# Second biases of a mixture of experts added per tile of rows by VectorE, with the stream stored by group and shorter runs of weight loads

**Profile.** The page is one execution under the profiler, slowest core; times in us unless marked ns, Lnnn a source line. Parts: engine busy times, 40 slices in busy tenths (PEclk is TensorE's granted clock), DMA queues, the critical chain, the costliest instruction groups (busy, mean ns, idle before and its releaser), DMA issues.

```text
span 718.9 us, 13701 instructions
## 1 busy us (share of the span) xinstructions
PE 563.7 (78%) x4135; PEld 399.1 (56%) x4136; DVE 451.2 (63%) x1194; ACT 309.9 (43%) x645; POOL 263.5 (37%) x275
## 2 busy tenths in 40 slices
PE   4867784698599688998847145789999999999990
PEld 3755143253366455575625143577777777877760
DVE  4698599644676398268696838636555656555550
ACT  2666685275743233335544413034434343434330
POOL 2252533110310146006357273214544454565421
PEclk9879557588799979999859555589999999999996
DMA  8600800000000029806987889802232322222324
GB/s 269 219 1 1 117 1 0 1 0 1 0 1 1 0 33 195 125 1 64 155 120 100 89 136 118 190 17 47 46 46 45 44 44 44 44 44 44 44 31 131
DMA packets 48019, 46.99 MB, mean 65 GB/s; under 512 B 6022, under 2 KB 42090, under 8 KB 47947
## 3 DMA queue, kind: packets, MB, share of 16 engines
q0 software_dynamic: 33216, 31.36, 32.5%
q1 hardware_dynamic: 14763, 15.12, 6.7%
HBM read 49.66 MB, written 11.47 MB: 85 GB/s over the span
## 4 chain that ended last, share of the span: by engine, by line
PE 56%; DVE 20%; ACT 7%; issue 4%; DVEq 4%; DMA 3%; POOL 2%; ACTq 1%; SPq 0%; POOLq 0%
PE ps L2236 15%; PE ps L1770 13%; PE ps L2244 9%; PE ps L2246 5%; PE ps L2021 3%; DVE stats L1172 2%; DVE EWS L1324 2%; PE ps L1957 2%; DVE EWS L1326 2%; DVE EWS L1315 1%; POOL EWS L608 1%; DVE acc L1412 1%; PE ps L2220 1%; DMA split_rows<-EWS 1%; PE ps L1953 1%
## 5 line engine op out<-in xcount | busy, mean ns | idle before, releaser
L2236 PE MATMUL ps<-xT,EWS 128*128 128x128 bf16 x1872 | 159.2, 223 | 5.6 <-DVE xT L1681 4.3
L2236 PEld LDWEIGHTS ps<-xT,EWS 128*128 x1872 | 132.5, 99 | 43.1 <-issue 8.0
L1151 ACT ACTIVATE hid<-ps,expert_b 128x128 f32<-128x128 f32 x312 | 84.6, 382 | 109.7 <-PE ps L2236 109.6
L2244 PE MATMUL ps<-EWS,hid 128*128 x312 | 118.5, 382 | 2.0 <-DVE hid L1700 1.6
L772 POOL DMA_INDIRECT sum_rows<-rows_out,dst_now x39 | 69.9, 1794 | 113.6 <-DVE src_now L1691 79.8
L2246 PE MATMUL ps<-EWS,hid 128*128 x312 | 85.5, 274 | 0.0
L1681 DVE COPY xT<-ps 128x512 bf16<-128x512 bf16 x39 | 16.5, 423 | 78.3 <-PE ps L2220 78.3
L594 POOL TENSOR_SCALAR rstd<-moments 128x4 f32<-128x4 f32 x28 | 11.6, 413 | 119.3 <-DVEq L1176 119.0
L763 POOL DMA_INDIRECT rows_in<-split_rows,src_now x39 | 41.3, 1058 | 33.2 <-DVE src_now L1691 22.6
L1700 DVE TENSOR_TENSOR hid<-hid 128x1024 bf16<-128x1024 f32 x39 | 48.0, 1230 | 3.9 <-issue 1.4
L649 POOL TENSOR_SCALAR EWS<-EWS 128x1024 bf16<-128x1024 f32 x16 | 17.5, 1095 | 83.6 <-ACT EWS L939 75.9
(11 more groups left out here) (275 smaller groups left out, 1120.6 us busy)
## 6 DMA issues: line engine op xcount, KB each, us to landing
EWS<-in_L_ffn_W_dram POOLq DMA_DIRECT2D x64, 256.0 KB, 9.1
res<-in_x_dram SPq DMA_DIRECT2D x4, 512.0 KB, 7.9
res<-EWS POOLq DMA_DIRECT2D x4, 512.0 KB, 9.7
acc<-f2b_s POOLq DMA_DIRECT2D x4, 512.0 KB, 8.0
split_rows<-EWS SPq DMA_DIRECT2D x4, 512.0 KB, 9.0
sum_rows<-res SPq DMA_DIRECT2D x4, 512.0 KB, 4.4
EWS<-in_L_ffn_w_dram SPq DMA_DIRECT2D x1, 1024.0 KB, 9.1
stage_in<-in_L_ffn_w_dram SPq DMA_DIRECT2D x1, 1024.0 KB, 11.2
```

Of the source, the lines that this page charges most:

```text
L1151: last = act.activation(hid[:, v, m * P:(m + 1) * P], bank(2 + 2 * v + m // 4)[:, (m % 4) * P:(m % 4 + 1) * P], ACT.Gelu_apprx_tanh, bias= ...
L2236: last = pe.matmul(dst, lhsT, rhs, start=(n == 0), stop=(n == len(terms) - 1))
L2244: pe.matmul(at, hid16[:, v, 0, m, :], expert_w2_at(EWS, e, m, 2, DC, H, D), start=(m == 0), stop=False)
```

**Old kernel.**

| what | value |
|---|---|
| median of three runs (lowest to highest) | 719.4 us (718.76 to 720.94) |
| the profiled execution's own time | 720.6 us |
| its span | 718.9 us |
| PE, busy share of the span | 563.7 us, 78% |
| DVE | 451.2 us, 63% |
| ACT | 309.9 us, 43% |
| POOL | 263.5 us, 37% |
| PE busy between 482 and 700 us (the loop over tiles) | 211.25 of 218 us, granted clock 1.00 |
| PE busy between 454 and 465 us (end of routing) | 8.08 of 11 us, granted clock 0.50 |
| DMA busy share between 375 and 440 us (tail and start of routing) | 0.88 |

**Reference program.**

```python
x = x + tanh(g_xattn[0]) * cross_attention(layernorm(x), ctx)
x = x + tanh(g_ffn[0])   * quantised_ffn(layernorm(x))
x = x + tanh(g_xattn[1]) * attention_block(layernorm(x), ctx)
n = layernorm(x)                                   # the rows that the experts read
scores = softmax(n @ Wg + bg)
s, idx = top_k(scores, 2);  s = s / (s.sum() + 1e-8)
combine = sum_k s[k] * onehot(idx[k], 8)
moe = sum_e combine[..., e:e+1] * (gelu(n @ W1[e] + b1[e]) @ W2[e] + b2[e])
x = x + tanh(g_ffn[1]) * moe
```

**Change tried.** Four things are changed.

1. TensorE no longer forms `combine @ b2`, ScalarE no longer copies `combine` transposed, and VectorE no longer adds the products to `res`. Instead all second biases are loaded once, broadcast to all partitions, into a buffer that is free by then (`second_bias`, 8 x 256 per partition). In each tile VectorE reads the tile's expert into a register, multiplies that expert's bias by the row weights into `rows_out`, and adds both halves of the product to it.
2. `res` is stored to `sum_rows` group by group, as soon as the group's last normalisation has read it.
3. SyncE no longer waits for its stores before the barrier; GpSimd does that behind it, ahead of the last expert's loads.
4. In the tail GpSimd issues the low halves in runs of 4, 4, 3, 4 and 2 between the inverse roots that VectorE waits for, instead of 9 and 8.

A Gelu of one column at the end of ScalarE's routing work and a later wait of TensorE for the low halves belong to it too.

```diff
+        second_bias = stage_in[:].rearrange("p a n -> p (a n)").rearrange("p (e d) -> p e d", e=E)
 # SyncE
+            sp.wait_ge(su_tern, 2)
+            vec(stage_in[:].rearrange("p a n -> p (a n)"), e2b.rearrange("e d -> (e d)"), in_b2)
...
+            def store_base(b, g):
+                sp.wait_ge(d_n4, GB * b + g + 1)
+                t = TB * b + G * g
+                sp.dma_start(sum_tiles[:, t:t + G, :], res[:, t:t + G, :]).then_inc(base_stored, 16)
             for b in range(B):
                 for g in range(GB):
                     store_split(b, g)
-            sp.wait_ge(d_stored, 16 * GB * B)
+                for g in range(GB):
+                    store_base(b, g)
             stage_end(sp, END_3)
...
-            for n in range(NT // 4):
-                sp.wait_ge(r_b2_in, n + 1)
-                sp.dma_start(sum_tiles[:, 4 * n:4 * n + 4, :], res[:, 4 * n:4 * n + 4, :]).then_inc(base_stored, 16)
 # GpSimd
                         add_bias(y, 1)
-                        load_low(11, EARLY * EBLK)
+                        load_low(11, 15)
+                        d_rsqrt(y, 0, 2)
+                        load_low(15, 19)
+                        d_rsqrt(y, 1, 2)
+                        load_low(19, 22)
+                        d_rsqrt(y, 0, 3)
+                        load_low(22, 26)
+                        d_rsqrt(y, 1, 3)
...
-            load_low(EARLY * EBLK, EARLY * EBLK + LATE)
+            load_low(26, EARLY * EBLK + LATE)
...
+            pool.wait_ge(d_stored, 16 * GB * B)
             load_high(E - 1)
             load_low((E - 1) * EBLK, E * EBLK)
 # ScalarE
-            act.wait_ge(r_cT_psum, 1)
-            for n in range(NT // 4):
-                last = act.activation(combineT[:, 4 * n:4 * n + 4, :].rearrange("e t p -> e (t p)"),
-                                      ps[0:E, 4 + n, :], ACT.Copy)
-            last.then_inc(r_cT, 1)
             negate((E - 1) * EBLK, E * EBLK)
+            act.activation(unread[:], zero_col[:], ACT.Gelu_apprx_tanh)
 # VectorE, take_y
-                dve.wait_ge(m_y_psum, j[0] + 1)
+                e = dve.value_load(tile_expert[0:1, bass.ds(j[0], 1)], min_val=0, max_val=E - 1)
...
-                dve.tensor_scalar(rows_out[:, u, :], y[:, 0:D], w, None, ALU.mult)
-                dve.drain()
-                dve.scalar_tensor_tensor(rows_out[:, u, :], y[:, D:2 * D], w, rows_out[:, u, :], ALU.mult, ALU.add
-                                         ).then_inc(m_y, 1)
+                dve.tensor_scalar(rows_out[:, u, :], second_bias[:, bass.ds(e, 1), :].rearrange("p o d -> p (o d)"),
+                                  w, None, ALU.mult)
+                dve.drain()
+                dve.wait_ge(m_y_psum, j[0] + 1)
+                for part in range(2):
+                    last = dve.scalar_tensor_tensor(rows_out[:, u, :], y[:, part * D:(part + 1) * D], w,
+                                                    rows_out[:, u, :], ALU.mult, ALU.add)
+                    if part == 0:
+                        dve.drain()
+                last.then_inc(m_y, 1)
...
-            for n in range(NT // 4):
-                dve.wait_ge(r_b2, n + 1)
-                for h in range(2):
-                    t = 4 * n + 2 * h
-                    r = res[:, t:t + 2, :].rearrange("p j d -> p (j d)")
-                    last = dve.tensor_tensor(r, bank(B2_BANKS[n] + h), r, ALU.add)
-                last.then_inc(r_b2_in, 1)
 # TensorE
-            (16 transposes of combine, 16 products with e2b_s in four parts, and their waits)
             pe.wait_ge(r_expert, 1)
-            pe.wait_ge(r_b2_in, 4)
-            pe.wait_ge(low_in, 16 * EBLK * E)
             tile_in((0, 0), 0)
             tile_in((1, 1), 0)
+            pe.wait_ge(low_in, 16 * EBLK * E)
             pe.wait_ge(r_packed, 1)
```

More of the change, by code:

```diff
@@ L110, in gated_blocks_kernel @@
         bg_s = keep("bg_s", [P, E])
-        e2b_s = keep("e2b_s", [E, D])
         zero_col = keep("zero_col", [P, 1])
@@ L287, in gated_blocks_kernel @@
         combine = sb5("combine", [P, NT, E])
-        combineT = sb5("combineT", [E, NT, P])
+        unread = sb5("unread", [P, 1])
         strictly_lower = sb5("strictly_lower", [P, P])
@@ L333, in gated_blocks_kernel @@
         in_vec, in_vec2, in_late = sem("in_vec"), sem("in_vec2"), sem("in_late")
+        in_b2 = sem("in_b2")
         HIGH_SETS = ((0, 1), (2, 3), (4,), (5, 6), (7,))
@@ L373, in gated_blocks_kernel @@
                              "r_code", "r_expert"))
-        r_shift, r_combine, r_cT_psum, r_cT, r_b2, r_b2_in = (sem(n) for n in (
-            "r_shift", "r_combine", "r_cT_psum", "r_cT", "r_b2", "r_b2_in"))
+        r_shift, r_combine = sem("r_shift"), sem("r_combine")
         r_packed = sem("r_packed")
@@ L470, in rows4 @@
             return ap.unsqueeze(1).to_broadcast([P, G, ap.shape[-1]])
-        B2_BANKS = (4, 6, 0, 4)
         LATE = (E - 1 - EARLY) * EBLK
@@ L533, in _ @@
                 mat(dst[:], src, in_late)
-            sp.dma_start(e2b_s[:], e2b).then_inc(in_late, 16)
             for dst, src in ((f2b_s, f2b), (gamma_s, gamma), (beta_s, beta), (bg_s, bg)):
@@ L724, in _ @@
                             add_bias(y, g)
-                    for g in range(GB):
-                        d_rsqrt(y, g, 2)
                     if not last_turn:
+                        for g in range(GB):
+                            d_rsqrt(y, g, 2)
                         load_low(0, 4)
-                    for g in range(GB):
-                        d_rsqrt(y, g, 3)
-                    if not last_turn:
+                        for g in range(GB):
+                            d_rsqrt(y, g, 3)
                         load_low(4, 11)
-            load_low(EARLY * EBLK, EARLY * EBLK + LATE)
+            load_low(26, EARLY * EBLK + LATE)
             pool.sem_inc(stage_done, 1)
@@ L778, in _ @@
                 gather(j, j % U)
-            pool.wait_ge(base_stored, 16 * (NT // 4))
+            pool.wait_ge(base_stored, 16 * GB * B)
             scatter(0, 0, None)
@@ L1368, in _ @@
             a_inverses(TB + G, G)
-            dve.wait_ge(in_late, 16 * 8)
+            dve.wait_ge(in_late, 16 * 7)
             def c_attended(b, i):
@@ L1709, in take_y @@
                 y, w = bank(1 + 6 * (j[1] % 2)), row_weight[:, j[1] % WR:j[1] % WR + 1]
-                dve.tensor_scalar(rows_out[:, u, :], y[:, 0:D], w, None, ALU.mult)
+                dve.tensor_scalar(rows_out[:, u, :], second_bias[:, bass.ds(e, 1), :].rearrange("p o d -> p (o d)"),
+                                  w, None, ALU.mult)
                 dve.drain()
-                dve.scalar_tensor_tensor(rows_out[:, u, :], y[:, D:2 * D], w, rows_out[:, u, :], ALU.mult, ALU.add
-                                         ).then_inc(m_y, 1)
+                dve.wait_ge(m_y_psum, j[0] + 1)
[5 more added lines that the diff above has]
+                last.then_inc(m_y, 1)
+            dve.wait_ge(in_b2, 16)
             for j in range(U):
@@ L1991, in _ @@
             second_layer(TB - 1)
-            pe.wait_ge(in_late, 16 * 8)
+            pe.wait_ge(in_late, 16 * 7)
             def c_queries(b, g):
@@ L2184, in _ @@
             pe.matmul(bank(1)[:, 0:NT * E], ones5[:], flat_count, start=True, stop=True).then_inc(r_prefix, 1)
[L2185 to L2198, removed]
             for q in range(NTK // 8):
@@ L2208, in _ @@
                     pe.drain().then_inc(r_code, 1)
-            second_biases(2)
-            pe.wait_ge(r_b2_in, 1)
-            second_biases(3)
             def tile_in(j, turn):
```

**Forecast.** The prediction took the tail up to the barrier, the routing and the TensorE-filled tile loop as what matters: 719.4 - 7.3 - 3.2 - 1.2 + 0.5 = 708.2 us, range 703.5 to 713.5 us.

**Outcome.** Change in run time: -1.0%.

The kernel now takes 710.89 us, the median of 12 runs (708.37 to 716.19), beside 719.12 us for the kernel before (12 runs, 714.93 to 721.17). The ratio is 0.9896 with a 95% interval of 0.9875 to 0.9916, so the change brings 7.5 us (6.0 to 9.0). The profiled execution took 709.38 us, its span is 707.6 us.

What follows compares the result with a forecast made beforehand.

Steps and rivals of the forecast that it cites:

- The root in time: Tail: short load runs let GpSimd's inverse root through in time, saving about 2.9 of VectorE's 4.27 us of idling.
- The barrier: End of the tail: without the store wait it opens at about 421.2 instead of 428.56 us, 7.3 us gained.
- Routing: Behind the barrier: bias products holding 7.35 us go, packing and gathered rows take some 4 us; 3.2 us gained.
- Table load: Start of the loop: a Gelu on one column takes the 1.28 us table load off it; 1.2 us gained.
- The loop: Loop over tiles: VectorE's added pass and register read fit in over 1 us spare a tile; 0.5 us lost in all.
- strongest way to the other side: Loop: read and pass take 1.6 us a tile, split 0.4 us late in 39 tiles, about 723 us; slower: chance 0.07.

**Why the direction and the range held, and why the gain was smaller than forecast.**

The main cause of the gain is that the barrier no longer waits for SyncE's stores. Before, it opened 4.67 us after VectorE's last work, when the last store of `split_rows` had landed; now it opens 0.24 us after it. With that wait put back alone the kernel took 716.7 us instead of 710.9 (ratio to the kernel before 0.9967 instead of 0.9896), and with the earlier barrier and the short runs alone, the biases still on TensorE, it took 713.4 us, 5.2 of the 7.5 us. The forecast was 708.2 us with a range of 703.5 to 713.5; measured were 710.9 us.

- **The root in time, 2.9 us forecast: right up to the stream.** VectorE idled 4.27 us for an inverse root that GpSimd formed behind nine loads, and the forecast let short runs of loads bring 2.9 us of that back. The idling is gone, and the addition to the stream started at 398.50 us instead of 403.57, which is 2.94 us after taking off the tail's earlier start of 2.13 us.
- **The barrier, 7.3 us forecast, 5.56 measured: this is the step that failed.** The forecast let it open at "424.05 less 2.9, about 421.2 us", so it let the whole gain of the earlier root reach the barrier. That sum took GpSimd's loads as free for VectorE. With short runs these loads lie beside VectorE's two last normalisations, which took 2.35 and 2.20 us instead of 1.38 and gave 1.8 of the 2.9 us back. With the loads held until these had ended, both took 1.38 us and the barrier opened 7.34 us earlier than before the change, the forecast's figure; the time did not fall by more than the noise (709.5 us, ratio 0.9891). The Trainium skill, page "SBUF — State Buffer", section "Who interferes with whom", says that GpSimd shares a pair of ports with VectorE, that whichever of the two issues first holds it for a whole instruction, and that `tensor_scalar` can be of the kind that takes it. The two slow passes, before which GpSimd's loads had begun, agree with that; a pass of the kernel before that kept its 1.38 us beside other loads does not (see the last section).
- **Routing, 3.2 us forecast, 3.10 measured: right in size.** The forecast let the packing of the expert numbers and the landing of the first gathered rows take the place of the bias products' end. The landing did: TensorE waited 5.86 us for these rows, until 452.07 us. The packing had ended at 450.08 us and held nothing. No wait for the last expert's low halves appeared.
- **Table load, 1.2 us forecast, 1.08 measured, plus 1.56 us that were not foreseen.** TensorE's wait ahead of the third tile fell from 2.4 to 1.3 us, and its clock stayed at full speed there. Without the early Gelu the wait was 2.40 us again, the clock fell again, and the kernel took 713.5 us.
- **The loop, 0.5 us of loss forecast, 2.1 measured: mis-sized, and in another place.** The forecast counted 0.5 us for VectorE's register read and added pass in each tile. They fit into VectorE's spare time, since the loop over tiles lost 0.86 us in all. But VectorE's subtraction now starts just ahead of the indirect stores and holds them up: their mean on GpSimd rose from 1.79 to 2.39 us, and as each waits for the one before, the end came 1.27 us later. With the biases left out, the mean was 1.95 us and the stretch from TensorE's last product to the output store 2.17 us shorter.

That the clock's 1.56 us, which nobody had forecast, made up for the 1.6 us by which the loop's loss was counted too small is luck. With the 1.78 us of the slow normalisations added, the stages come to 10.95 us, near the 11.2 us that were forecast.

The move of the biases to VectorE shows no gain of its own. With everything but the early Gelu the kernel took 713.5 us (0.9935), with the earlier barrier and the short runs alone 713.4 us (0.9927). In the two traces of before and after, the routing gained 3.10 us and the loop and its end lost 2.13.

The forecast's strongest way to the other side, a split of the hidden values that comes late in each of the 39 tiles, did not happen: where the register is read, VectorE idles about 0.5 us per tile, and that was covered.

The stages of the two traces sum to 9.2 us, the comparison of runs gives 7.5 (6.0 to 9.0). Each trace is one execution, and the difference is left open.

**What to carry to other kernels.**

At a barrier, look for the engine that arrives last and what it waits for: a store that nobody reads before a later point is waited for there, not at the barrier. When DMA issues of GpSimd are spread to let a result through, look at which of VectorE's passes they will then lie beside, and price those passes by the rows. A chain of stores that wait for each other counts as an engine of its own: here a longer issue in each was covered by the loop, and it showed at the end.

**What the runs showed of the hardware.**

GpSimd's indirect store takes its time by where it starts against VectorE's subtraction of two SBUF operands. In the kernel before, one that started at 603.95 us, 0.01 us ahead of such a subtraction, took 1.59 us. In the changed kernel the store at 610.55 us, 0.18 us behind the start of one, took 2.51 us and ended 1.46 us after the subtraction; the one at 605.14 us likewise ended 1.46 us after it. All seven traces agree: of 273 stores 177 started more than 0.05 us behind the start of such a subtraction and before its end, and every one of them ended 1.41 to 1.52 us after it; the other 96 took 1.55 to 1.71 us. In the kernel before 9 of the 39 stores came behind, in the changed kernel 37, and with the biases left out 16. So a store that comes second waits for the end of the pass. The section of the Trainium skill named above says that an operation of VectorE with two SBUF inputs contends with a GpSimd operation that reads SBUF, and these rows agree. The subtraction took 1.22 to 1.28 us in all seven traces, also where a store had just started ahead of it, so that it is held up in turn does not show.

Not every load of GpSimd slows the normalisation: in the kernel before, the second one lay beside loads that began at 415.95 us and still took 1.38 us. Those began with blocks of the first layer; the loads beside the slow passes of the changed kernel began with blocks of the second layer. Which property counts was not tried.

TensorE's granted clock fell behind the longer waits ahead of the third tile and not behind the shorter ones. After 1.32 us of idling in the changed kernel the window over that tile shows 1.00 (2.4 GHz). After 2.40 us in the kernel without the early Gelu, groups of six products soon took 0.84 instead of 0.50 us at a clock of 0.50 (1.2 GHz, from 470.40 to 472.50 us), until they took 0.50 us again from 472.79 us on. The two kernels with the biases on TensorE idled 2.41 and 2.44 us there, and their clock fell likewise, to 0.51 and 0.50.
